# 16-head attentions on TensorE: value products and V's projection cut into pieces of 32 stationary columns on four column strips

**Profiler page.** How to read it: one execution, slowest core, us unless ns; L and a number is a source line. 1 busy time by engine, 2 the same in 40 slices (tenths; PEclk the granted TensorE clock), 3 DMA queues, 4 the chain that set the end, 5 groups by cost and what they waited for, 6 DMA issues and landing times. The chain is left out here.

```text
span 1875.2 us, 63422 instructions
## 1 busy us (share of the span) xinstructions
PE 1620.9 (86%) x24719; PEld 1365.9 (73%) x24719; DVE 1422.6 (76%) x3215; ACT 952.6 (51%) x2012; POOL 1408.6 (75%) x1270
## 2 busy tenths in 40 slices
PE   4999999999989364999999999999997688277776
PEld 3888888777778253778888888888886588277676
DVE  6988888888876914889898888888885756755554
ACT  3777887777763323454454544444443610344443
POOL 3887787988975554899999998888885267766654
PEclk9999999999999576999999999999999789588888
DMA  8000050000000414444444343433342364522211
GB/s 256 12 10 9 9 190 14 20 17 17 18 8 1 135 38 123 114 115 116 122 108 108 96 97 97 97 97 97 97 98 49 92 216 145 171 65 62 61 57 35
DMA packets 155077, 154.08 MB, mean 82 GB/s; under 512 B 37246, under 2 KB 106944, under 8 KB 154160
## 3 DMA queue, kind: packets, MB, share of 16 engines
q1 hardware_dynamic: 128912, 125.14, 24.7%
q0 software_dynamic: 6704, 15.61, 2.9%
q10 hardware_dynamic: 19312, 11.48, 2.3%
HBM read 58.77 MB, written 26.71 MB: 46 GB/s over the span
## 5 line engine op out<-in xcount | busy, mean ns | idle before, releaser
L1455 POOL TENSOR_TENSOR wa_rot<-wa_rot,wa_cross 128x1024 f32<-128x1024 f32 x128 | 306.9, 2397 | 44.1 <-DVE wa_cross L1673 43.0
L417 POOL TENSOR_TENSOR sa_sd<-sa_sd,sa_mx 128x1024 f32<-128x1024 f32 x128 | 245.2, 1916 | 78.2 <-DVE sa_mx L665 77.8
L1670 DVE TENSOR_TENSOR wa_rot<-wa_ps_qk,cos 128x1024 f32<-128x1024 f32 x128 | 155.6, 1216 | 36.8 <-PE wa_ps_qk L1521 36.7
L1620 ACT COPY wa_pt<-wa_ps_svt 128x1024 f32<-128x1024 f32 x64 | 64.9, 1015 | 220.7 <-PE wa_ps_svt L1557 220.7
L665 DVE TENSOR_REDUCE sa_mx<-sa_sd 128x16 f32<-128x1024 f32 x128 | 154.8, 1209 | 0.0
L1461 POOL TENSOR_TENSOR wa_sd<-wa_sd,wa_mx 128x1024 f32<-128x1024 f32 x64 | 121.8, 1904 | 34.2 <-DVE wa_mx L1686 33.8
L545 PEld LDWEIGHTS sa_ps_o<-sa_vbd,sa_pt 128*64 128x64 f32 x4096 | 135.0, 138 | 11.5 <-issue 8.1
L1521 PE MATMUL wa_ps_qk<-wa_xt,l_wk 128*128 128x128 f32 x1024 | 134.5, 286 | 9.7 <-DVE wa_cross L1673 9.5
L545 PE MATMUL sa_ps_o<-sa_vbd,sa_pt 128*64 128x18 f32 x4096 | 139.2, 210 | 1.8 <-DVE sa_o L694 1.8
L1521 PE MATMUL wa_ps_qk<-wa_xt,l_wq 128*128 128x128 f32 x1024 | 134.2, 285 | 6.4 <-DVE wa_cross L1673 4.1
L534 PE MATMUL sa_ps_st<-ident,sa_sd 128*128 128x128 f32 x1024 | 135.8, 276 | 3.7 <-ACT sa_sd L606 1.5
(11 more groups left out here) (313 smaller groups left out, 4307.0 us busy)
## 6 DMA issues: line engine op xcount, KB each, us to landing
wa_whole<-wa_rot SPq DMA_DIRECT2D x1024, 64.0 KB, 2.0
choice_dram<-sa_zero_rows SPq DMA_DIRECT2D x32, 256.0 KB, 3.2
choice<-choice_dram ACTq DMA_DIRECT2D x22, 256.0 KB, 4.0
x_res<-in_x_dram SPq DMA_DIRECT2D x16, 256.0 KB, 6.7
sa_ctx_t<-in_ctx_t_dram SPq DMA_DIRECT2D x64, 64.0 KB, 1.8
c_index<-in_index_dram SPq DMA_DIRECT2D x2, 2048.0 KB, 7.7
xn_dram<-c_xn SPq DMA_DIRECT2D x16, 256.0 KB, 3.0
cs_ctx_t<-in_ctx_t_dram SPq DMA_DIRECT2D x16, 256.0 KB, 2.9
```

The source lines that it names most:

```text
L417: pool.tensor_tensor(sd[:, v % 4], sd[:, v % 4], mx[:, v % 4].unsqueeze(2).to_broadcast([P, H0, SEQ]), ALU.subtract).then_inc(sub_ready, 1)
L1455: pool.tensor_tensor(rot[n][:, v % 2], rot[n][:, v % 2], cross[n][:], ALU.add)\
L1670: dve.tensor_tensor(rot[n][:, v % 2].rearrange("p f j t -> p (f j) t"), src.rearrange("p f j t -> p (f j) t"), bc(k.cos[:], 1, 2 * QUADS), ...
```

**Old kernel.**

| | before |
|---|---|
| time, median of 3 | 1821.8 us (1820.24 to 1823.75) |
| span of the profiled execution | 1875.2 us |
| PE busy over the span | 1620.9 us (86%), 24719 MATMULs |
| PEld (weight loads) busy | 1365.9 us (73%), 24719 LDWEIGHTS |
| DVE busy | 1422.6 us (76%) |
| ACT busy | 952.6 us (51%) |
| POOL busy | 1408.6 us (75%) |

**Task.**

```python
def _L0_attn_ref(x, Wqkv_w, Wqkv_b, out_w, out_b, distance_decay):
    qkv = x @ Wqkv_w.T + Wqkv_b
    qkv = qkv.reshape(b, s, 3, H, D).transpose(2, 0, 3, 1, 4)
    q, k, v = (qkv[0], qkv[1], qkv[2])
    scores = jnp.einsum('bhsd,bhtd->bhst', q, k) / jnp.sqrt(jnp.asarray(D, x.dtype))
    ...
    attn = jax.nn.softmax(scores, axis=-1)
    out = jnp.einsum('bhst,bhtd->bhsd', attn, v)
    ...
x = x + _L0_attn_ref(_layernorm(x, axis=-1), L0_attn_Wqkv_w, ...)
x = x + _L0_xattn_ref(_layernorm(x, axis=-1), ctx_1024, ctx_1024, mask_BxSxS2_ik1, ...)
x = x + _L0_ffn_ref(...)
x = x + _L1_attn_ref(...)
x = x + _L1_xattn_ref(...)
x = x + _L1_ffn_ref(...)
```

**Patch.** In V's projection and in the value products, each piece of 64 stationary columns becomes two pieces of 32, written to PSUM partitions 0 to 31, 32 to 63, 64 to 95 and 96 to 127. The moving operands stay 128 and 18 columns wide, so each of them is streamed for twice as many products: 32 value products (64 MATMULs) and 8 of V's projection (16 MATMULs) in an item. The results, their places and every semaphore stay as they were.

```diff
+QUARTER = 32
...
             def project_v(n, t, v, cross):
...
                 for b in range(2):
 
-                    for half in range(2):
-                        mm = pe.matmul(ps_kv[half * SEQ:(half + 1) * SEQ, 1 + b], kv[:, b * SEQ:(b + 1) * SEQ],
-                                       wv[:, half], start=True, stop=True)
+                    for quarter in range(4):
+                        rows = slice(b * SEQ + quarter % 2 * QUARTER, b * SEQ + (quarter % 2 + 1) * QUARTER)
+                        mm = pe.matmul(ps_kv[quarter * QUARTER:(quarter + 1) * QUARTER, 1 + b], kv[:, rows],
+                                       wv[:, quarter // 2], start=True, stop=True)
                 mm.then_inc(v_made, 1)
...
             def values(n, t, v, cross):
...
                 for m in range(PAIRS):
-                    for b in range(2):
-                        rows = slice(b * SEQ, (b + 1) * SEQ)
-                        mm = pe.matmul(o_ps[rows, 2 * m:2 * m + 2], pt[:, v % 2, m, rows], vbd[:, v, b, m],
+                    for quarter in range(4):
+                        rows = slice(quarter * QUARTER, (quarter + 1) * QUARTER)
+                        mm = pe.matmul(o_ps[rows, 2 * m:2 * m + 2], pt[:, v % 2, m, rows], vbd[:, v, quarter // 2, m],
                                        start=True, stop=True)
                 mm.then_inc(o_made, 1)
```

**Effect.** Run time went up by 1.4%.

| | before | after |
|---|---|---|
| time, median (lowest to highest) | 1822.8 us (1820.2 to 1830.1), 4 runs | 1850.2 us (1844.6 to 1852.3), 4 runs |
| ratio to before | | 1.0136, 95% interval 1.0113 to 1.0159 |
| span of the profiled execution | 1875.2 us | 1850.5 us |
| last value product starts at | 561.5 us | 589.5 us |
| PE busy, MATMULs | 1620.9 us, 24719 | 1581.9 us, 29837 |

What follows compares the result with a forecast made beforehand. TensorE was taken to bound the two 16-head attentions; 0.06 us for values and 0.03 for V's projection made 0.09 to 0.10 us an item, 12 us over 128 items, so 1834 us, range 1792 to 1905.

Steps and rivals of the forecast that it cites:

- TensorE bounds the stage: In the two 16-head attentions TensorE is busy 99.9 of every 100 us, so per-item changes reach the end 128 times.
- At the tightest spacing in the rows: Value products: 64 MATMULs at the 18.3 ns of 64 by 64 tiles take 1.17 us, 0.06 us more per item.
- V's projection costs 0.03 us more: V's projection, per item: 16 MATMULs at an estimated 43 ns take 0.69 us, against 0.66 us for eight.
- The strongest way to the other side: Four parallel strip chains cut values to about 0.95 us, V's projection to 0.60: 0.22 us an item, 1794 us; faster 0.33.
- If strips pair up only two at a time: Both products: V's projection alone gains 0.4 us an item in time, values something too, up to 1900 us and beyond.

**Why the prediction missed the size.**

**The outcome and its cause.** The change made the kernel slower by 27 us in the medians (1.36%, or 25 us, by the ratio of the runs), and the forecast was 12 us slower. The direction came out as forecast by luck, since the reason given for it was wrong. The measured cost comes from TensorE's program, not from its array. With 32-column pieces the loop body of eight items grows from 1240 to 1880 recorded instructions in the self-attention, and from 1183 to 1823 in the cross-attention. Each of the eight taken returns to the top then takes 3.4 to 3.7 us from the branch to the next instruction, with a 16 KB load of instructions landing in that time, where the kernel before took 0.27 to 0.30 us and loaded none once a loop was past its first return. TensorE is at half its clock for 3.4 to 6.8 us behind that. Over the two steps at a return that is 8.95 + 5.24 us, where two quiet steps (steps away from the returns) take 2 times 3.88: 6.4 us more. Over the eight returns the same sum gives 46 us. With the changed kernel's loops on TensorE written out and nothing else altered the time fell from 1850.2 to 1805.3 us. With the 64-column pieces left alone and the loop body doubled to 16 items, the time rose from 1825.3 to 1843.1 us, by gaps of 3.4 to 4.8 us at its four returns. So it is the length of the loop body that makes them, and not the pieces.

The Trainium skill, on the page "Runtime: NRT & Kernel Launch", section "Instruction fetch mechanics", says that a taken branch to a target outside the current window of two pages makes the engine wait for a fetch of the target's page. The trace agrees on the wait, with 3.4 to 3.7 us, and not on the window: a body of 1240 instructions, more than two pages of 256, returned with no load. The same section gives TensorE room for 2048 instructions. By that an 1880-instruction body would stay, and it doesn't: on queue 8 the trace has 31 loads of 16 KB from 120 to 250 us after and none before. The measurement decides. In these runs bodies of 1183 and 1240 recorded instructions were held, and the shortest that was not had 1695 (the cross-attention of the kernel with only the value products cut).

**TensorE bounds the stage, so what it gains or loses in an item reaches the end.** This held for the steps. Quiet self-attention steps fell from 4.17 to 3.88 us and cross-attention steps from 3.96 to between 3.66 and 3.84 (3.72 in most steps with the loops written out).

**At the tightest spacing in the rows, 18.3 ns, 64 value MATMULs take 1.17 us, 0.06 more than before.** This is the first step that failed. The tightest spacing in the rows was taken as the best that the pieces could do, though it came from another shape, tiles of 64 by 64. The 32-column MATMULs follow each other every 12.0 ns, and in a self-attention step the 64 of them take 0.76 us where 32 took 1.06. The term has the wrong sign: 0.3 us gained.

**V's projection costs 0.03 us more.** It took 0.65 us for sixteen MATMULs and 0.66 for eight. With V's projection put back to 64 columns and the value pieces kept, the quiet self-attention step grew from 3.88 to 3.99 us, so V's pieces are a gain there. In the cross-attention they are not: in the passes that follow a return the median step took 3.83 us with them and 3.66 without (the two steps at the return left out).

**The strongest way to the other side: each strip's own chain of load and stream binds, and four chains in parallel shorten the step by 0.22 us, to 1794 us.** This came nearest for the array, as the quiet steps show: 0.29 and 0.24 us an item, by 64 items each, are 34 us. By the spacings, a strip now takes a MATMUL every 48 ns (4 times 12.0) and took one every 68 ns before (2 times 34), so both the number of strips and the shorter pieces count; no run separates the two. With TensorE's loops written out for both piece sizes, 17 of the 34 us arrive (1822.7 to 1805.3). The trace of the 32-column pieces without loops has quiet steps of 3.88 and 3.72 us, with single steps of 4.5 to 5.6 among them, most densely while the zero rows are stored (5.33, 3.89, 4.67, 4.48, 4.34 us). The straight code asks for an instruction block every 4 to 5 us (113 packets in 500 us, against 71 for the 64-column pieces, whose steps are even). At fifteen places of its trace 0.46 to 1.57 us pass between the starts of two TensorE instructions with no releaser, 12.5 us in all. Each of these pauses ended 1.3 to 1.7 us after a packet of instructions had landed, much as at the returns. The 64-column pieces without loops have no such pause. So late instructions fit these long steps too, though no run changed them alone.

**If strips pair up only two at a time, 1900 us and beyond.** This needs 0.4 us more for V's projection in each item. That took 0.65 us, as before, which rules it out.

**The term that was missing.** The number of instructions was counted in the forecast only as matmul time. Nothing in it asked what 640 more instructions in the loop body do to the loop. In the changed kernel the quiet steps give -34 us, the two steps at each return +46 us, and the other long steps +14 us (16 us over the quiet ones, against 2 before). The sum is 26 us, near the 27 measured.

What stays open is why the gap is longer where the body is shorter: with the value pieces alone it lasts up to 5.3 us, and the kernel took 1860.4 us. In 17 of the 20 gaps of the three kernels that have them, the branch ended 1.3 to 1.6 us after the last 16 KB packet of instructions had landed, so the length follows the packets. Why these land later in one kernel than in another no run shows, nor whether the place of a loop in the program plays a part.

**What to carry to other kernels.**

When a change multiplies the instructions inside an engine's hardware loop, count the instructions between two returns of that loop, and look for packets on the instruction queue while it runs. In the kernels here, none on TensorE's queue meant that the body was held, and a steady stream in a loop meant that each return waited. Here that turned a gain of 17 us into a loss of 27, and writing TensorE's loops out made the changed kernel faster than the one before (1805.3 us against 1825.3). The closest spacing seen in a profile is that of its shape and no bound for another shape; cutting stationary pieces to match the free column strips paid here although it doubled the number of matmuls (17 us, seen with TensorE's loops written out).

**What the runs showed of the hardware.**

- Column strips of 128 rows with their own short pieces do run side by side: 12.0 ns from one 128 by 32 MATMUL with 18 moving columns to the next, where 128 by 64 pieces took 34 ns. The change doubled the pieces and took 98.5 us for 139.2.
- V's projection kept its time with twice the MATMULs: 16 in 0.65 us where eight took 0.66, so 41 ns each against 82.
- From the branch of a loop of 1240 TensorE instructions to the next instruction it took 0.27 to 0.30 us, with nothing loaded on queue 8 from 120 to 250 us. Loops of about 1750, 1880 and 2400 loaded theirs again while they ran, and it took 3.4 to 5.3 us at each return.
- At each of these 20 long returns a 16 KB packet of instructions landed between the branch and the next instruction. In 17 of them the branch ended 1.3 to 1.6 us after the last such packet.
- A gap of about 4 us on TensorE was followed by 3.4 to 6.8 us, in one kernel up to 10.2 us, at the lower of its two clock levels (a granted clock of 0.5, which is 1.2 GHz). The first score block after a gap took 1.16 us, where it takes 0.69 at full clock.
- The releaser that a profile names for such a gap can be wrong: "POOL sa_km" stood beside a gap in which TensorE's own sequencer was between its branch and its next instruction.
